# One edge tile a turn of the first layer is gathered raw in the input stage and projected in its turn

**Trace summary.** The page is one execution under the profiler, slowest core; times in us unless marked ns, Lnnn a source line. Parts: engine busy times, 40 slices in busy tenths (PEclk is TensorE's granted clock), DMA queues, the critical chain, the costliest instruction groups (busy, mean ns, idle before and its releaser), DMA issues. The chain is left out here.

```text
span 7371.3 us, 124465 instructions
## 1 busy us (share of the span) xinstructions
PE 3516.4 (48%) x20040; PEld 3248.4 (44%) x20041; DVE 3055.7 (41%) x9213; ACT 817.0 (11%) x1832; POOL 3707.7 (50%) x3766
## 2 busy tenths in 40 slices
PE   7444343344444444364444434344444443539999
PEld 6333333333333333353333333333333333438998
DVE  5333333333333333443333333333333335655665
ACT  3000000000000000130000000000000003434444
POOL 3444444444444444364444444444444442557777
PEclk8666666666666666676666666666666665559999
DMA  5222222222222222132222222222222221534554
GB/s 182 69 71 70 71 69 68 71 71 70 70 68 68 68 70 70 52 105 69 68 69 71 70 72 69 68 69 71 72 70 68 68 69 64 150 85 75 78 77 76
DMA packets 318227, 559.35 MB, mean 76 GB/s; under 512 B 137057, under 2 KB 204033, under 8 KB 318018
## 3 DMA queue, kind: packets, MB, share of 16 engines
q0 software_dynamic: 190848, 449.23, 23.3%
q1 hardware_dynamic: 100098, 100.65, 4.9%
q10 hardware_dynamic: 27200, 8.60, 0.6%
HBM read 477.60 MB, written 80.47 MB: 76 GB/s over the span
## 5 line engine op out<-in xcount | busy, mean ns | idle before, releaser
L798 POOL DMA_INDIRECT c_messages<-h,c_indices x2996 | 2832.9, 946 | 3042.5 <-DVE c_indices L878 2188.6
L845 PE MATMUL c_partial<-c_onehot,c_messages 128*128 128x128 f32 x12504 | 2261.2, 349 | 3498.8 <-issue 2072.5
L845 PEld LDWEIGHTS c_partial<-c_onehot,c_messages 128*128 128x128 f32 x12504 | 2081.5, 256 | 3674.7 <-issue 2240.9
L896 DVE TENSOR_TENSOR sums<-sums,c_partial 128x256 f32 x3126 | 1317.8, 422 | 3746.9 <-remote 1942.3
L863 DVE TENSOR_SCALAR c_onehot<-iota,edge_dst,edge_w 128x128 f32<-128x128 f32 x3136 | 1113.0, 355 | 0.1
L784 ACT ACTIVATE sums<-c_z,columns 128x192 f32 x256 | 93.6, 416 | 5797.1 <-issue 5797.1
L1824 POOL DMA_INDIRECT out<-ffn_result,ffn_table x210 | 335.7, 1598 | 99.9 <-issue 54.6
L1865 PE MATMUL ffn_ps<-ffn_xT,ffn_w_tile 128*128 128x256 f32 x1680 | 380.9, 380 | 0.0
L1865 PEld LDWEIGHTS ffn_ps<-ffn_xT,ffn_w_tile 128*128 128x128 f32 x1680 | 311.7, 191 | 38.2
L1508 POOL DMA_INDIRECT table<-rt_entry,rt_slot x196 | 187.8, 958 | 184.1 <-DVE rt_slot L1656 128.1
L1807 POOL DMA_INDIRECT ffn_rows<-tokens,ffn_table x218 | 229.2, 1052 | 67.9 <-issue 63.7
(11 more groups left out here) (188 smaller groups left out, 2437.0 us busy)
## 6 DMA issues: line engine op xcount, KB each, us to landing
c_messages<-h SPq DMA_DIRECT2D x8320, 1.0 KB
c_messages<-h ACTq DMA_DIRECT2D x8320, 1.0 KB
c_messages<-h,c_indices POOLq DMA_INDIRECT x2996
x<-in_x SPq DMA_DIRECT2D x28, 896.0 KB, 4.5
h<-pi_h SPq DMA_DIRECT2D x14, 896.0 KB
out<-rt_x SPq DMA_DIRECT2D x14, 896.0 KB
tokens<-rt_tokens SPq DMA_DIRECT2D x14, 896.0 KB
h<-ph_h SPq DMA_DIRECT2D x24, 512.0 KB
```

The lines of the kernel that those rows point to most:

```text
L798: pool.indirect_dma_start(messages[:, k, :], None, source, bass.IndirectOffsetOnAxis(ap=indices[:, k:k + 1], axis=0)).then_inc(s_message[k ...
L845: last = pe.matmul(partial[:, k % TURN_BANKS, g * P:(g + 1) * P], messages[:, slot, g * P:(g + 1) * P], onehot[:, k % TURN_ONEHOTS, :], st ...
L896: dve.tensor_tensor(where, where, partial[:, k % TURN_BANKS, 0:C].rearrange("p (g n) -> p g n", g=CG), ALU.add).then_inc(s_added, 1)
```

**Starting point.**

| | value |
|---|---|
| time, median of 3 | 7385.75 us (7383.89 to 7392.17) |
| profiled execution, its own time | 7373.02 us |
| its span | 7371.3 us |
| busy: TensorE / VectorE / ScalarE / GpSimd | 48% / 41% / 11% / 50% |
| granted TensorE clock, 1000 to 2000 us | 0.66 |
| 1000 to 2000 us: busy TensorE / VectorE / ScalarE / GpSimd | 405.36 / 363.19 / 16.07 / 483.19 us |
| 50 to 100 us (input stage): busy TensorE / VectorE / GpSimd | 50.00 / 38.03 / 21.37 us |
| 50 to 100 us: DMA share, GB/s | 0.66, 249 |

**Reference program.**

```python
def _hconv(x, src, dst, ew, w1, b1, w2, b2, g, b):
    h = jax.nn.relu(x @ w1 + b1)
    msg = ew[:, None] * h[src]
    agg = jax.ops.segment_sum(msg, dst, num_segments=x.shape[0])
    h = agg @ w2 + b2
    return jax.nn.relu(_bn(h, g, b))
...
xn = _layernorm(x)                   # 12500 nodes x 256 channels
h = _hconv(xn, src, dst, ew, c1...)  # 200000 edges, sorted by dst
h = relu(_bn(h)); h = _hconv(h, src, dst, ew, c2...)
x = x + relu(_bn(h) + xn)
x = x + mixture_of_8_experts(_layernorm(x))   # top 2 of 8
```

**Modification.** The sums get two more blocks of 128 columns. In the input stage GpSimd gathers, for each of the 65 turns, the raw rows of `x` of edge tile 22 of that turn, into columns of the sums that are not summed into until later turns. In layer 1 GpSimd gathers 22 tiles a turn instead of 23. VectorE copies the raw rows away, puts zeros back, takes mean and variance and the inverse root by Newton steps; TensorE transposes and projects the rows, and VectorE scales, biases and clips them into slot 22. VectorE's loop covers two turns an iteration, in both layers. The input stage loads `x` into three buffers instead of two, and the centred `w1` is kept for layer 1. The planning stage tests in addition that the columns are free long enough.

```diff
+RAW_STEP = FETCHED - 1
+RAW_HALVES = ((0, 12), (12, RAW_STEP))
+SUM_COLS = NODES_PAD + 3 * P
+RAW_FIRST = SUM_COLS - (TURNS + 1) // 2 * C
+RAW_PER_STEP = P / TURN
+assert RAW_FIRST % P == 0 and (TURNS - 1) // 2 * C + RAW_FIRST + C <= SUM_COLS
+ROOT_GUESS = float(0x5F3759DF)
+ROOT_STEPS = 3
+RAW_LINKS = 5 + 3 * ROOT_STEPS
...
+            def gather_raw(turn):
+                if turn == RAW_IN_PADS:
+                    pool.wait_ge(t["pads_stored"], 16 + 32 * (TILE // P))
+                step = turn * TURN + RAW_STEP
+                pool.indirect_dma_start(raw_rows(t, turn % 2, turn // 2), None, d["x"],
+                                        bass.IndirectOffsetOnAxis(ap=t["edge_src"][:, step:step + 1], axis=0)
+                                        ).then_inc(t["raw_loaded"], 16)
+            for turn in range(RAW_PER_GROUP):
+                gather_raw(turn)
             for g in range(N):
                 pool.wait_ge(s_var, g + 1)
                 var = of_nodes[:, g * G:(g + 1) * G, 1]
                 pool.tensor_tensor(var, var, minus_half[:], ALU.pow).then_inc(s_rstd, 1)
-                if g == PADS_HELD:
-                    pool.wait_ge(t["pads_stored"], 16 + 32 * (TILE // P))
-                zero_sums(g * G, G)
+                for turn in range((g + 1) * RAW_PER_GROUP, (g + 2) * RAW_PER_GROUP if g < N - 1 else TURNS):
+                    gather_raw(turn)
+                if g < RAW_FIRST // (GROUP * P):
+                    zero_sums(g * G, G)
...
+            def turn_raw(turn):
+                pe.wait_ge(s_raw_taken, turn + 1)
+                for k in range(CG):
+                    last = pe.transpose(raw_turned[:, k * P:(k + 1) * P], raw_now[:, k * P:(k + 1) * P],
+                                        t["ident"][:])
+                last.then_inc(s_raw_turned, 1)
+            def multiply_raw(turn):
+                pe.wait_ge(s_raw_copied, turn + 1)
+                if not isinstance(turn, int):
+                    pe.wait_ge(s_raw_scaled, turn)
+                for k in range(CG):
+                    last = pe.matmul(raw_product[:, 0:C], rawT[:, k * P:(k + 1) * P], w1[:, k, :],
+                                     start=(k == 0), stop=(k == CG - 1))
+                last.then_inc(s_raw_product, 1)
...
+                    if with_raw and steps == TURN:
+                        if k == 2:
+                            turn_raw(i)
+                        if k == 4:
+                            multiply_raw(i)
...
+                    elif k == RAW_STEP and with_raw:
+                        pe.wait_ge(s_raw_ready, i + 1)
...
+            def link(turn, ins):
+                links[0] += 1
+                ins.then_inc(s_raw_chain, 1)
+                dve.wait_ge(s_raw_chain, turn * RAW_LINKS + links[0])
+            def raw_statistics(turn, rows):
+                links[0] = 0
+                if isinstance(turn, int):
+                    dve.wait_ge(t["raw_loaded"], 16 * TURNS)
+                dve.tensor_copy(raw_now[:], rows).then_inc(s_raw_taken, 1)
+                gate(dve, s_raw_taken, turn + 1, passed)
+                dve.tensor_scalar(rows, t["zeros"][:], 0.0, None, ALU.add).then_inc(s_raw_zeroed, 1)
+                links[0] += 1
+                dve.bn_stats(raw_stats[:], raw_now[:]).then_inc(s_raw_chain, 1)
+                gate(dve, s_raw_chain, turn * RAW_LINKS + links[0], passed)
+                link(turn, dve.bn_aggr(raw_moments[:], raw_stats[:]))
+                link(turn, dve.tensor_scalar(raw_moments[:, 1:2], raw_moments[:, 1:2], EPS, None, ALU.add))
+                link(turn, dve.tensor_scalar(raw_guess[:], raw_moments[:, 1:2].bitcast(I32), 1, None,
+                                             ALU.logical_shift_right))
+                link(turn, dve.tensor_scalar(raw_guess[:], raw_guess[:], -1.0, ROOT_GUESS, ALU.mult, ALU.add))
+            def raw_root_step(turn):
+                y, var = raw_guess[:].bitcast(F32), raw_moments[:, 1:2]
+                link(turn, dve.scalar_tensor_tensor(raw_root[:], y, -0.5, var, ALU.mult, ALU.mult))
+                link(turn, dve.tensor_tensor(raw_root[:], raw_root[:], y, ALU.mult))
+                link(turn, dve.scalar_tensor_tensor(y, raw_root[:], 1.5, y, ALU.add, ALU.mult))
+            def copy_raw(turn):
+                dve.wait_ge(s_raw_turned, turn + 1)
+                dve.tensor_copy(rawT[:], raw_turned[:, 0:C]).then_inc(s_raw_copied, 1)
+            def scale_raw(turn):
+                dve.wait_ge(s_raw_product, turn + 1)
+                dve.scalar_tensor_tensor(raw_biased[:], raw_product[:, 0:C], raw_guess[:].bitcast(F32), b1[:],
+                                         ALU.mult, ALU.add).then_inc(s_raw_scaled, 1)
+            def relu_raw(turn):
+                dve.wait_ge(s_raw_scaled, turn + 1)
+                dve.tensor_scalar(messages[:, RAW_STEP, :], raw_biased[:], 0.0, None, ALU.max).then_inc(s_raw_ready, 1)
+                dve.wait_ge(s_raw_zeroed, turn + 1)
...
+                        if k == 0:
+                            raw_statistics(i, raw_rows(t, place, round_))
+                        if k == 3:
+                            copy_raw(i)
+                        if 3 < k <= 3 + ROOT_STEPS:
+                            raw_root_step(i)
+                        if k == 8:
+                            scale_raw(i)
+                        if k == 9:
+                            relu_raw(i)
...
-            with dve.Fori(1, TURNS) as i:
-                turn_of(i, TURN, True)
+            with dve.Fori(0, TURNS // 2) as i:
+                turn_of(i * 2 + 1, TURN, True, 1, i)
+                turn_of(i * 2 + 2, TURN, True, 0, i + 1)
...
-        sum_by_turns(nc, d, t, source, layer)
+        sum_by_turns(nc, d, t, source, layer, layer == "c1")
...
-        t["sums"] = sb("sums", [P, CG, NODES_PAD + P], F32)
-        sums_at = nc.sbuf_base - CG * (NODES_PAD + P) * 4
+        t["sums"] = sb("sums", [P, CG, SUM_COLS], F32)
...
+                    t["x_first"] = [t["x"][:, 0, :, :], t["x"][:, 1, :, :], t["x_third"][:]]
```

More of the change, by code:

```diff
@@ L89 @@
 W1_AT, W2_HIGH_AT, W2_AT = 0, WEIGHT_WORDS, 2 * WEIGHT_WORDS
-assert W2_AT + WEIGHT_WORDS <= CG * (NODES_PAD + P) and WEIGHT_WORDS <= NODES_PAD < W2_AT
+assert W2_AT + WEIGHT_WORDS <= CG * SUM_COLS and WEIGHT_WORDS <= NODES_PAD < W2_AT
 def by_groups(rows):
@@ L98, in group_reading @@
 def group_reading(word):
-    return min(word % (NODES_PAD + P) // (GROUP * P), GROUPS - 1)
+    return min(word % SUM_COLS // (GROUP * P), GROUPS - 1)
 def gate(eng, sem, value, passed):
@@ L126 @@
 PAD_WORDS = TABLE_ROWS // P * 2
-PADS_HELD = (NODES_PAD - PAD_WORDS) // (GROUP * P)
-assert STEP_CHUNKS * STEP_CHUNKS * P // 2 <= NODES_PAD + P
+RAW_IN_PADS = 2 * ((NODES_PAD - PAD_WORDS - RAW_FIRST) // C)
+assert STEP_CHUNKS * STEP_CHUNKS * P // 2 <= SUM_COLS
 def plan_tiles(nc, d, t):
@@ L141, in plan_tiles @@
         late = sb("late", [P, K], F32)
+        room_ends = sb("room_ends", [P, K], F32)
+        early = sb("early", [P, K], F32)
         g_src = sb("g_src", [P, K, P], I32)
@@ L175, in _ @@
             x_view = by_groups(d["x"][0:NODES_PAD, :])
-            for u in range(2):
-                sp.dma_start(t["x"][:, u, :, :], x_view[:, u, :, :]).then_inc(t["x_loaded"][u], 16)
+            for u in range(X_BUFS):
+                sp.dma_start(t["x_first"][u], x_view[:, u, :, :]).then_inc(t["x_loaded"][u], 16)
             sp.dma_start(t["first_w1"][:], d["c1_w1"].rearrange("(k p) c -> p k c", p=P)).then_inc(t["first_loaded"], 16)
@@ L243, in _ @@
             link(dve.tensor_tensor(late[:], late[:], exceeds[:], ALU.add))
+            link(dve.tensor_scalar(room_ends[:], due_i[:], RAW_PER_STEP / (Z_COLS // TURN),
+                                   float(RAW_FIRST - 2 * P + Z_AT * RAW_PER_STEP), ALU.mult, ALU.add))
+            link(dve.tensor_tensor(early[:], room_ends[:], first_dst[:], ALU.is_lt))
+            link(dve.tensor_tensor(late[:], late[:], early[:], ALU.add))
             dve.tensor_reduce(exceeding[:], late[:], mybir.AxisListType.X, ALU.add).then_inc(s_exceeding, 1)
@@ L303, in plan_steps @@
         g_ew = sb("g_ew", [P, K, P], F32)
-        f_src = sb("f_src", [P, K, P], F32)
+        f_src = g_src[:].bitcast(F32)
         f_dst = sb("f_dst", [P, K, P], F32)
@@ L384, in _ @@
             dve.wait_ge(s_rows[0], 16 * K)
-            dve.tensor_copy(f_src[:], g_src[:]).then_inc(s_float[0], 1)
+            dve.tensor_copy(f_src, g_src[:]).then_inc(s_float[0], 1)
             dve.wait_ge(s_rows[1], 16 * K)
@@ L434, with raw_rows @@
 LAG = 3
+X_BUFS = 3
+RAW_PER_GROUP = 4
+assert RAW_PER_GROUP * (GROUPS + 1) <= TURNS
+assert RAW_FIRST % (GROUP * P) == 0
+def raw_rows(t, k, pair):
+    return t["sums"][:, k, bass.ds(RAW_FIRST + pair * C, C)]
 def project_input(nc, d, t):
@@ L440, in project_input @@
         G, N = GROUP, GROUPS
-        x, s_x = t["x"], t["x_loaded"]
+        x, s_x = t["x_first"], t["x_loaded"]
```

(95 more changed lines are left out.)

**After the run.** Run time went up by 2.3%.

The changed kernel took 7555.77 us (7537.34 to 7563.21) beside 7383.23 us (7376.36 to 7392.17) for the kernel before in the same runs: a ratio of 1.0233, interval 1.0222 to 1.0244, or 172 us more. So the two profiles differ by 194 us where the medians differ by 172.

A forecast was written before the change was run, and what follows sets the result against it. The prediction took the row queues of SyncE and ScalarE to end each turn, with room for the gathers: 7385.75 - 32 (quicker rows) + 10 (input stage) = 7364 us, range 7280 to 7455 us.

The forecast's parts named there:

- The two queues that fetch the 24th tile row by row end a turn: Both sum stages: SyncE's and ScalarE's row fetches, 64 a turn on SyncE's queue, were read as ending each 45.3 us turn.
- The gathers have some room: Sum stages: GpSimd's 23 gathers, 28.8 us a turn, were not binding; had they bound alone, the change would give 81 us.
- an estimate of 0.5 us a turn: Layer 1: rows are issued somewhat quicker beside fewer gathers, 65 x 0.5 = 32 us saved.
- 5.1 us of VectorE's work a turn fit in 6 us of room and in idle time: Layer 1, steps 0 to 9: VectorE's added 2.9 + 2.2 us a turn fits the room before step 23; nothing charged.
- The input stage costs 10 us: Input stage: TensorE binds beside 65 added gathers (81 us of GpSimd); 10 us charged for late variances and last landings.
- The way to the other side: Layer 1: step 11's index copy loop sets the turn, 1.3 us longer, about 7480 us; slower by over 0.2% had chance 0.30.

**Why the forecast of 7364 us was wrong.**

The measured time was 7556 us, 2.3% above the kernel before, where 0.3% below was forecast. In both layers a turn is 24 tiles of edges, steps 0 to 23; GpSimd's gathers are issued in two halves a turn, and each half waits until VectorE, having added the steps before, copies the next indices. The main cause is VectorE's added work in the turns of layer 1, 19 operations a turn: it costs about 199 us. With the projection left out the kernel took 0.9915 of the time before, and with VectorE's part of it alone 1.0185.

TensorE's transposes and projection add about 35 us, the raw gathers in the input stage 14 us, and the gather that layer 1 saves each turn gives back about 77 us. These four give 171 us, but the 77 is what the run without the projection gained (63 us) plus the 14, so that they meet the measured 172 us is no test of them. The profiles are one: in layer 1 GpSimd waited 244 us longer for indices and spent 81 us less on gathers, and the 163 us between them are 2.5 us a turn.

- **The two queues that fetch the 24th tile row by row end a turn.** Right in part: they hold it back, but the gathers and VectorE's steps do so too. With half as many row DMAs for the same bytes the kernel before took 0.921 of its time, and SyncE, which had waited 0.7 us in a millisecond, then waited 380 us.
- **The gathers have some room.** Wrong. Without the projection one gather less a turn shortened a turn by 1.3 us, its whole pitch, and one gather more in the changed kernel cost 1.6 us. The row queues issued 47 rows in 9 us without gathers and 11 in 9 us beside them, so time that gathers take is largely lost to the rows. The forecast had this effect as an estimate of 0.5 us a turn; it was worth 1.2 to 1.3.
- **5.1 us of VectorE's work a turn fit in 6 us of room and in idle time.** This is the step that failed. The work was sized a third too high (VectorE is busy 3.8 us a turn more, not 5.1), and still 3.1 us a turn of it lengthen the kernel where nothing was charged. The 6 us between the index copy behind step 22 and the turn's last product, step 23, were read as slack, and VectorE's idle time as time to spare. While GpSimd issues gathers, VectorE gets at most six adds done and then waits for TensorE's report of the next product, for up to 8.5 us here and for 12.11 us where the raw work came twelve steps later. Most of what is left falls between the last gather and the index copy that releases the next ones: in the turn looked at, that stretch (from step 2's add) grew from 7.0 to 11.3 us. Moving the work twelve steps behind only moved the stretch, and gave 48 us.
- **The input stage costs 10 us.** It cost 13.7 us in the profiles.
- **The way to the other side.** The forecast named as its rival the loop from step 11's index copy to the next gathers, lengthened by half of VectorE's 5.1 us: 2.6 us a turn and 7480 us. That mechanism was the right one in the main. Its size was 3.6 us a turn with TensorE's part, and part of that runs through the row queues, which it left out.

What stays open: with half the row DMAs the change costs 92 us instead of 172 us, so part of the cost goes through the row queues; which part of their work it displaces was not separated. No run shows why TensorE's reports and the row queues' instructions come late while GpSimd issues. And layer 2 took 20 us more in the profile of the changed kernel than in the one before, which no run explains.

**What to carry to other kernels.**

Idle time of an engine is only room if the engine can run in it: look in the timeline at what it does beside the busy phase of the others, and do not take the share. Where a loop alternates between a phase that slows the others and a quiet phase, price added work near its full length (here 3.1 of VectorE's 3.8 us a turn) until a run shows otherwise, and price time taken from the slowing phase as well (1.2 to 1.6 us for a gather of 1.25 us). Before one engine's load is traded for another's, leave the work out once: here one gather saved a turn was worth 77 us, and the work that paid for it cost 235 us.

**What the runs showed of the hardware.**

- Indirect gathers of 128 rows of 1 KB went out at a pitch of 1.25 us in the kernel before and in the changed one. Beside them the row copies issued by SyncE and ScalarE, which are direct, fell from 47 to 11 in 9 us, and a register move in SyncE's queue took 0.70 us instead of 0.03.
- Beside the gathers the semaphore events of TensorE's products came late and in bunches: four within 0.2 us, at 1529.49 to 1529.68 us of the kernel before, 7 us after the matmuls of the first of these products had begun.
- The Trainium skill, "DMA: Bandwidth & Descriptors", section "SWDGE vs HWDGE vs iDMA", says that GpSimd writes its descriptors to rings in SBUF, from which VectorE can lock it out in its two-port modes, and that DMAs issued from SyncE or ScalarE are immune to that interference. Here the disturbance ran the other way: the copies of SyncE and ScalarE slowed beside GpSimd's gathers, 11 issues in 9 us against 47.
- The Trainium skill, "SBUF — State Buffer", section "SBUF: two separate sides", has one port pair that GpSimd shares with VectorE operations in a two-port mode or with two SBUF inputs, and whichever starts first holds it for its whole instruction. By that rule the adds that waited, with one input in SBUF and one in PSUM, would want the pair only in a two-port mode. The waits of 8.5 and 12.11 us here do not look like that: they lasted across six and seven gather instructions of 0.95 us with 0.30 us between them, some five adds ran at full pace beside the first gathers, and each wait ended 0.1 us behind a semaphore event of TensorE. No run here tested the lock itself.
- In the queue of SyncE, the loading of 32 registers from SBUF took 2.12 us at 1538.3 us of the kernel before, and it issued no row meanwhile; it does this twice a turn.
